# Token routing of a mixture-of-experts stage: five batches, row numbers made by TensorE

### What is the reference?

```python
x = _ln(hidden_after_attn, ln2_weight, ln2_bias).reshape(-1, H)      # N = 4096 tokens, H = 128
probs = jax.nn.softmax(x @ router_weight, axis=-1)                   # 8 experts
top_p, top_i = jax.lax.top_k(probs, 2)
top_p = top_p / jnp.sum(top_p, -1, keepdims=True)
order = jnp.argsort(top_i.reshape(-1))
...
cap = int(np.ceil(N * TOP_K / N_EXP * CAP_F))                        # 1280 rows per expert
keep = within < cap                                                  # within: rank among the expert's rows
...
act = jax.nn.gelu(jnp.einsum('ech,ehf->ecf', exp_in, moe_w1), approximate=False)
exp_out = jnp.einsum('ecf,efh->ech', act, moe_w2).reshape(N_EXP * cap, H)
weighted = exp_out * padded_probs[:, None]
moe = jnp.zeros((N, H)).at[padded_ids].add(weighted)
return hidden_after_attn + moe.reshape(S, B, H)
```

### What was edited?

There are five batches of columns (12, 8, 4, 4, 4). The first three are normed and chosen within the steps, the last two behind them. The row of the queue is now rank x 8 + expert, and TensorE makes it whole: its counting matrices hold 8 in place of 1, and a matmul with the identity brings in the expert's index or the last total of the batch before. VectorE then only picks the row by a product and a sum, for all batches; POOL does nothing but store. The experts read their chunk of the queue with a stride of 8 rows. The first pass over the logits reads them from PSUM. ScalarE norms the rows, with a scale and a shift per column; the mean and the variance come from one aggregate operation per column. The sums of products of probabilities and values are made by accumulating transposes.

```diff
-                pool.memset(before[:, :], 1.0)
+                pool.memset(before[:, :], float(E))
...
-                pool.iota(expert_base[:, :], [[CAP, E]], base=0, channel_multiplier=0,
+                pool.iota(expert_index[:, :], [[1, E]], base=0, channel_multiplier=0,
...
-                pool.memset(onesb[:, :], 1.0).then_inc(consts, 1)
+                pool.memset(onesb[:, :], float(E)).then_inc(consts, 1)
...
-            BATCH = [(0, 12), (12, 20), (20, 28), (28, 32)]
+            BATCH = [(0, 12), (12, 20), (20, 24), (24, 28), (28, 32)]
...
-            NORM = ROUTE = (11, 15, 19, 21)
-            RANK = (13, 17, 20, 22)
-            CHOOSE = (12, 16, 20, 22)
-            PLACE = (20, 22)
...
+            NORM, CHOOSE, PLACE = (10, 14, 16), (11, 15, 17), (12, 16)
...
+            by_rank = queue.rearrange("(c p a e) f -> e c p a f", c=NCH, p=P, a=CH // P)
...
             def choose(chain, m):
                 dve, (a, b) = chain.engine, BATCH[m]
-                dve.wait_ge(lg_copied, m + 1)
-                lg, marked = logits[:, a:b, :], work[0][:, a:b, :]
-                for k in range(2):
+                dve.wait_ge(lg_ps, b // 4)
+                in_psum = plog[:, 0:(b - a) * E].rearrange("p (k e) -> p k e", e=E)
+                lg, marked = logits[:, a:b, :], marked_of[:, a:b, :]
+                for k, values in enumerate((in_psum, lg)):
 
                     top, r = tops[k][:, a:b], Z2[:, a:b, FIRST] if k == 0 else second[:, a:b]
-                    chain(dve.tensor_reduce(top, lg, AX.X, ALU.max))
-                    chain(dve.tensor_tensor(marked, lg, bcast(top, 2, E), ALU.is_equal))
+                    chain(dve.tensor_reduce(top, values, AX.X, ALU.max))
+                    chain(dve.tensor_tensor(marked, values, bcast(top, 2, E), ALU.is_equal))
                     chain(dve.tensor_tensor(marked, marked, bcast(rank_of[:, :], 1, b - a), ALU.mult))
                     chain(dve.tensor_reduce(r, marked, AX.X, ALU.max))
-                    chain(dve.tensor_tensor(picks[k][:, a:b, :], marked, bcast(r, 2, E), ALU.is_equal))
                     if k == 0:
-                        chain(dve.scalar_tensor_tensor(lg, picks[0][:, a:b, :], NEG, lg, ALU.mult, ALU.add))
-                dve.tensor_tensor(picked[:, a:b, :], picks[0][:, a:b, :], picks[1][:, a:b, :], ALU.add)\
-                   .then_inc(picked_ready, 1)
+                        chain(dve.tensor_tensor(picks[:, a:b, 0, :], marked, bcast(r, 2, E), ALU.is_equal))
+                        dve.scalar_tensor_tensor(lg, picks[:, a:b, 0, :], NEG, in_psum, ALU.mult, ALU.add)\
+                           .then_inc(lg_used, 1)
+                        dve.wait_ge(lg_used, m + 1)
+                dve.tensor_tensor(picks[:, a:b, 1, :], marked, bcast(r, 2, E), ALU.is_equal).then_inc(picked_ready, 1)
                 dve.tensor_tensor(gaps[:, a:b], tops[1][:, a:b], tops[0][:, a:b], ALU.subtract).then_inc(gap, 1)
                 dve.wait_ge(picked_ready, m + 1)
-                dve.wait_ge(gap, m + 1)
 
             def find_places(chain, m):
-                engine, (a, b) = chain.engine, BATCH[m]
-                places, spare, rk = work[0][:, a:b, :], work[1][:, a:b, :], ranks[:, a:b, :]
-                engine.wait_ge(counted_before, m + 1)
-
-                engine.wait_ge(ranks_copied, m + 1)
-                chain(engine.tensor_scalar(spare, rk, float(CAP), 4.0 * E * CAP, ALU.is_ge, ALU.mult))
-                chain(engine.tensor_tensor(places, rk, spare, ALU.add))
-                chain(engine.tensor_tensor(places, places, bcast(expert_base[:, :], 1, b - a), ALU.add))
-                for k in range(2):
-                    chain(engine.tensor_tensor(spare, picks[k][:, a:b, :], places, ALU.mult))
-                    over_experts(chain, place[k][:, a:b], spare)
-                    chain(engine.tensor_copy(put_at[k][:, a:b], place[k][:, a:b]))
-                engine.sem_inc(placed, 1)
-
-                if m + 1 < BATCHES:
-                    n = (b - a) // 2
-                    chain(engine.tensor_tensor(spare[:, 0:n, :], picked[:, a:a + n, :], picked[:, a + n:b, :], ALU.add))
-                    while n > 1:
-                        folded = n // 2
-                        chain(engine.tensor_tensor(spare[:, 0:folded, :], spare[:, 0:folded, :], spare[:, n - folded:n, :],
-                                                   ALU.add))
-                        n -= folded
-                    engine.tensor_tensor(picked_before[:, :], picked_before[:, :], spare[:, 0, :], ALU.add)\
-                        .then_inc(counted_before, 1)
-                    engine.wait_ge(counted_before, m + 2)
+                dve, (a, b) = chain.engine, BATCH[m]
+                dve.wait_ge(rows_copied, m + 1)
+                chain(dve.tensor_tensor(picked_rows[:, a:b, :, :], picks[:, a:b, :, :],
+                                        bcast(rows_of[:, a:b, :], 2, 2), ALU.mult))
+                chain(dve.tensor_reduce(place[:, a:b, :], picked_rows[:, a:b, :, :], AX.X, ALU.add))
+                dve.tensor_copy(put_at[:, a:b, :], place[:, a:b, :]).then_inc(placed, 1)
...
                 def factors(m):
-                    norm_factors(ln2_chain, *BATCH[m], False)
-
-                def normalised(m):
-                    for j in range(*BATCH[m]):
-                        ins = dve.tensor_scalar(Z2[:, j, 0:D], H2[:, j, :], mean[:, j:j + 1], r0[:, j:j + 1],
-                                                ALU.subtract, ALU.mult)
-                        if j % 4 == 3:
-                            ins.then_inc(z2_ready, 1)
-
-                for i in range(LAGS):
+                    a, b = BATCH[m]
+                    for j in range(a, b):
+                        ins = dve.bn_aggr(mean_var[:, j, :], stats[:, j, :])
+                    ln2_chain(ins)
+                    ve = variances[:, 0, a:b]
+                    ln2_chain(dve.tensor_scalar(ve, mean_var[:, a:b, 1], EPS, None, ALU.add))
+                    inverse_sqrt(ln2_chain, r0[:, a:b], ve, newton[:, 0, a:b])
+                    dve.scalar_tensor_tensor(shift2[:, a:b], mean_var[:, a:b, 0], -1.0, r0[:, a:b],
+                                             ALU.mult, ALU.mult)\
+                       .then_inc(factored, 1)
+
+                for i in range(S + 2):
                     if i < S:
                         qk_product(i)
+                    due(CHOOSE, i, lambda k: choose(choice_chain, k))
+                    due(PLACE, i, lambda k: find_places(choice_chain, k))
                     due(NORM, i, statistics)
                     if 0 <= i - 3 < S:
                         pv_product(i - 3, 0)
@@ -596,11 +568,20 @@
                         centre(i - 1)
                     if 0 <= i - 3 < S:
                         pv_product(i - 3, 1)
-                    due(NORM, i, normalised)
                     if 0 <= i - 2 < S:
                         normalise(i - 2)
-                    due(CHOOSE, i, lambda k: choose(queue_chain, k))
-                    due(PLACE, i, lambda k: find_places(queue_chain, POOLED + k))
+
+                statistics(BATCHES - 2)
+                factors(BATCHES - 2)
+                pv_product(S - 1, 0)
+                pv_product(S - 1, 1)
+                find_places(choice_chain, BATCHES - 3)
+                choose(choice_chain, BATCHES - 2)
+                statistics(BATCHES - 1)
+                factors(BATCHES - 1)
+                find_places(choice_chain, BATCHES - 2)
+                choose(choice_chain, BATCHES - 1)
+                find_places(choice_chain, BATCHES - 1)
...
                     for t in range(s + 1):
                         ins = pe.matmul(pO[:, a * P:(a + 1) * P], prodV[a][:, t, :], ident[:, :],
-                                        start=(t == 0), stop=(t == s))
+                                        start=(t == 0), stop=(t == s), is_transpose=True)
...
                 def rank(m):
+                    a, b = BATCH[m]
+                    n = b - a
+                    carry = expert_index[:, :] if m == 0 else rows_of[:, a, :]
+                    if m:
+                        pe.wait_ge(rows_copied, m)
                     pe.wait_ge(picked_ready, m + 1)
-                    pe.wait_ge(counted_before, m + 1)
-                    a, b = BATCH[m]
-                    mine = picked[:, a:b, :].rearrange("p n e -> p (n e)")
-                    out_ = plog[:, P:P + (b - a) * E]
-                    pe.matmul(out_, beforeb[:, :], mine, start=True, stop=False, skip_group_check=True)
-                    for d in range(1, b - a):
-                        pe.matmul(out_[:, d * E:], onesb[:, :], mine[:, 0:(b - a - d) * E], start=False, stop=False,
+                    out_ = plog[:, P:P + (n + 1) * E].rearrange("p (n e) -> p n e", e=E)
+                    pe.matmul(out_, ident[:, :], bcast(carry, 1, n + 1), start=True, stop=False,
+                              skip_group_check=True)
+                    for k in range(2):
```

(208 more changed lines are left out.)

30 lines of the change are left out of this document (5 added, 25 removed).

### What did one profiled run look like?

The page is one execution under the profiler, slowest core; times in us unless marked ns, Lnnn a source line. Parts: engine busy times, 40 slices in busy tenths (PEclk is TensorE's granted clock), DMA queues, the critical chain, the costliest instruction groups (busy, mean ns, idle before and its releaser), DMA issues. The chain is left out here.

```text
span 1195.0 us, 23717 instructions
## 1 busy us (share of the span) xinstructions
PE 902.1 (75%) x7371; PEld 725.3 (61%) x7371; DVE 801.5 (67%) x2399; ACT 394.1 (33%) x736; POOL 472.5 (40%) x572
## 2 busy tenths in 40 slices
PE   2898979108999924669999999689797910999991
PEld 1556769107999922446666666446576810899991
DVE  5499998604555566768888887449999750455554
ACT  1733221102222202525555556573332110222220
POOL 1000078772545581324333334100018776355551
PEclk9989799558999966969999999889988955899996
DMA  8996011002322230542111111000001101232226
GB/s 148 174 236 174 1 32 42 32 24 77 107 73 84 73 141 1 167 125 57 56 54 54 55 55 30 1 1 1 1 1 39 35 28 44 57 104 76 69 71 211
DMA packets 106645, 84.01 MB, mean 70 GB/s; under 512 B 18286, under 2 KB 95830, under 8 KB 105040
## 3 DMA queue, kind: packets, MB, share of 16 engines
q1 hardware_dynamic: 88160, 66.08, 21.6%
q0 software_dynamic: 9216, 12.40, 3.3%
q10 hardware_dynamic: 9200, 4.66, 1.4%
HBM read 42.74 MB, written 46.73 MB: 75 GB/s over the span
## 5 line engine op out<-in xcount | busy, mean ns | idle before, releaser
L948 POOL DMA_INDIRECT answers<-prodQ,answer_at x160 | 155.3, 971 | 169.8 <-DVE prodQ L924 122.7
L883 ACT ACTIVATE prodQ<-pair 128x1024 f32<-128x1024 f32 x80 | 81.9, 1024 | 300.0 <-PE pair L845 300.0
L712 POOL DMA_INDIRECT queue<-Z,put_at x128 | 149.7, 1169 | 41.2 <-issue 37.8
L892 DVE TENSOR_SCALAR prodQ<-bank,lnp 128x256 f32<-128x256 f32 x80 | 43.5, 543 | 173.8 <-PE bank L834 173.8
L845 PE MATMUL pair<-prodQ 128*128 128x256 f32 x640 | 157.2, 390 | 2.8 <-DVE prodQ L892 2.1
L636 PEld LDWEIGHTS pair<-ident,prodV 128*128 128x128 f32 x1088 | 132.7, 200 | 43.4 <-DVE prodV L564 35.4
L855 PE MATMUL bank<-prodQ 128*128 128x128 f32 x1280 | 155.7, 275 | 0.0
L1131 DVE TENSOR_REDUCE kT<-bank 128x3 f32<-128x384 f32 x256 | 134.9, 552 | 30.4 <-PE bank L1123 23.8
L636 PE MATMUL pair<-ident,prodV 128*128 128x128 f32 x1088 | 143.0, 288 | 15.2 <-DVE prodV L564 15.2
L855 PEld LDWEIGHTS bank<-prodQ 128*128 128x128 f32 x1280 | 149.4, 192 | 0.1
L1369 POOL TENSOR_SCALAR_AFFINE_SELECT prodV<-prodV 128x512 f32<-128x512 f32 x128 | 81.5, 637 | 141.2 <-ACT prodV L1494 141.0
(11 more groups left out here) (210 smaller groups left out, 1745.6 us busy)
## 6 DMA issues: line engine op xcount, KB each, us to landing
queue<-blank SPq DMA_DIRECT2D x2, 5280.0 KB, 36.4
prodQ<-queue SPq DMA_DIRECT2D x80, 132.0 KB
answers<-blank SPq DMA_DIRECT2D x2, 4096.0 KB, 29.3
prodQ<-in_L_ffn_moe_w_dram SPq DMA_DIRECT2D x32, 256.0 KB, 3.1
prodQ<-q_parts SPq DMA_DIRECT2D x33, 128.0 KB
V<-answers SPq DMA_DIRECT2D x16, 256.0 KB, 6.9
kT<-answers ACTq DMA_DIRECT2D x16, 256.0 KB, 7.6
q_parts<-kT SPq DMA_DIRECT2D x16, 192.0 KB, 2.6
```

Of the source, the lines that this page charges most:

```text
L712: pool.indirect_dma_start(queue, bass.IndirectOffsetOnAxis(ap=put_at[k][:, j:j + 1], axis=0), Z2[:, j, :], None, bounds_check=E * CAP - 1, ...
L883: act.activation(hidden[q % 2].rearrange("p a b -> p (a b)"), st_ps[q % 2][:, :, :].rearrange("p a c -> p (a c)"), ACT.Gelu).then_inc(h_re ...
L948: pool.indirect_dma_start(answers, bass.IndirectOffsetOnAxis(ap=answer_at[q % NCH][:, a:a + 1], axis=0), ye[q % 2][:, a * D:(a + 1) * D], ...
```

### How long did it take before?

| | |
|---|---|
| time, median of three runs | 1201.45 us (1194.74 to 1201.71) |
| profiled execution, its own time | 1196.9 us |
| its span | 1195.0 us |
| its mean granted TensorE clock | 0.874 |
| PE busy | 902.1 us (75%) |
| DVE busy | 801.5 us (67%) |
| POOL busy | 472.5 us (40%) |
| ACT busy | 394.1 us (33%) |
| all indirect stores into the queue (128, both halves), busy | 149.7 us, 1169 ns each |
| norming of the first batch's 12 columns by DVE, second half | 3.15 us |
| choice of the first batch's experts by DVE, second half | 3.54 us |
| all indirect stores of the experts' answers (160), busy | 155.3 us, 971 ns each |

### What was predicted before the run?

POOL's 64 serial indirect stores were taken to set each half's routing end. Freeing POOL of place arithmetic and choosing sooner would end the second half's at 974 us, saving 36 us a half, 72 in both: 1129 us, between 1103 and 1165.

### What happened to the run time?

Run time went down by 2.7%.

The changed kernel takes 1167.2 us (median of 4 runs, 1165.82 to 1169.57) beside 1201.6 us of the kernel before (median of 4). The ratio is 0.9734, 95% interval 0.9698 to 0.9771: 34 us sooner, less than half of the 72 us forecast, and 2 us outside the range of 1103 to 1165.

A forecast was written before the change was run, and what follows sets the result against it.

The forecast's parts named there:

- backlog of POOL: Second half's routing before the change: everything placed at 975.28 us, last store ends at 1010.04, so the last 35 us are backlog.
- the place arithmetic ahead of and between its stores: POOL's place arithmetic, taken off by the change: 16.8 us ahead of the first store and 6.4 us in the middle.
- The first store: Second half: forecast to start at 876 us, where it began at 909.80 before.
- The experts: Behind the routing: forecast to stay bound by TensorE, though their reads come in 528-byte pieces.
- POOL's stream of stores: Second half: 64 stores from 876 us without the middle break, forecast to end at 974.
- the last batch placed well ahead of that: Second half: placed near 962 us by a shorter chain and cheaper transposing sums; 8 stores of 1.28 us end at 972.
- the end of VectorE's last products of probabilities and values: Second half: taken at 941.4 us, as before the change, as the starting point for the last batch's placing.
- the start of attention step 12: VectorE, second half: put at 870 us against 865.47 before, with norming gone, a 3.5 us choice and a logits wait added.
- The wait for the first batch's logits: VectorE ahead of step 12, second half: estimated at some 4 us.
- The 64 stores of the second half: POOL: 93.8 us without the middle break, with 4 us more for meeting a busier VectorE.
- the 2.0 us at which the prediction saw the change lose: Stores under VectorE's products stretch to 2.0 us, gaps 2.3; 64 take 147 us, about 1228 us total; slower had chance 0.04.
- The last stretch: Second half, from the last placing near 962 us to the last store's end: 8 stores of 1.28 us, ending at 972.

### Why was the prediction right in direction and too large?

**The main cause of the gain.** Before, the end of each half was set by POOL's indirect stores, which had a backlog: the last of them ended 34.8 us after VectorE had placed the last batch, that is, had worked out its rows. In the changed kernel the last store ends 15.4 us after that placing. The last placing itself came no sooner; counted from the half's first query-key product it went from 180.0 and 179.3 us to 182.9 and 183.1. That makes 16.5 and 15.5 us in the two halves. Several parts work together. With the place arithmetic moved to VectorE alone the kernel took 1195.0 us (2 us gained). With the products also summed by accumulating transposes, and the second batch's places put behind the last products, it took 1180.6 us (17 gained). The whole change takes 1167.2 us (34 gained).

**What was right.** The end of the routing was read as backlog of POOL, with the place arithmetic ahead of and between its stores. The first store comes 28 us sooner in both halves. The experts were forecast to keep their pace, and in the second half they do: from the last store to the end of the program it is 185.0 us before (1195.0 - 1010.0) and 185.3 after (1166.6 - 981.3), with reads in 528-byte pieces.

**The step that failed.** The prediction let POOL's stream of stores set the end, 178 us behind the half's first product, and had the last batch placed well ahead of that, near 962 us or 166 us behind the first product. It was placed at 183, and in the changed kernel this moment sets the end, which came at 198.5: when the sums alone were turned back into plain matmuls, the last placing came 5.7 and 7.0 us later and the end as much, while the first store stayed within 1.4 us; when the first batch was chosen a step later and the first store came 8 us later, the end moved by 1 us or less. The term at fault is the end of VectorE's last products of probabilities and values, behind which the last batches are chosen and placed. The prediction left it where it was, at 941.4 us, though it had itself put the start of attention step 12 at 870, 4.5 us later than before. They end 15.5 us later in the second half (160.9 against 145.4), with more work and waits ahead of them in VectorE's order. By its timeline these are waits for logits of 8.71 and 1.40 us; the choice of the third batch, 2.5; statistics and factors of the third and fourth batches, 3.7 and 3.6; the places of two batches, 1.6. Off went 5.1 us of norming and a wait of 1.4. That is 21.5 - 6.5 = 15.0 of the 15.5 us. It is read from the timeline; no run took these pieces out one by one. Behind the products the chain did get shorter, from 33.9 to 22.1 us, close to the 20.6 forecast (941.4 to 962), and the last placing ends up 3.8 us later than before.

**The wait for the first batch's logits was forecast at 4 us and took 8.7, and it is not only a matter of where the choice stands.** It is most of the 6 us by which the first store came later than forecast (86.1 us behind the half's first product in place of 80). The logits of the first batch hang on a relay of ScalarE and TensorE. The timeline of ScalarE in the changed kernel's first half:

```profile
108.63 4.72 ACT L729 ACTIVATE Z<-H,tiny,factors 128x128 f32<-128x128 f32 x12 [3.43 <-DVE tiny L554]
...
114.15 0.77 ACT L712 ACTIVATE stageT<-pair,lnp 128x512 f32<-128x512 f32 x1
117.83 0.78 ACT L712 ACTIVATE stageT<-pair,lnp 128x512 f32<-128x512 f32 x1 [2.92 <-PE pair L638]
121.53 0.78 ACT L712 ACTIVATE stageT<-pair,lnp 128x512 f32<-128x512 f32 x1 [2.92 <-PE pair L638]
```

And of TensorE:

```profile
116.70 1.09 PE L638 MATMUL pair<-ident,Z 128*128 128x128 f32 x4
118.66 1.88 PE L646 MATMUL pair<-Wr,stageT 128*128 128x8 f32 x8 [0.87 <-ACT stageT L712]
120.39 1.09 PE L638 MATMUL pair<-ident,Z 128*128 128x128 f32 x4
122.36 1.88 PE L646 MATMUL pair<-Wr,stageT 128*128 128x8 f32 x8 [0.87 <-ACT stageT L712]
124.09 1.95 PE L617 MATMUL pair<-ident,prodV 128*128 128x128 f32 x8
```

ScalarE norms 12 columns in 4.72 us (VectorE took 3.15 before), and then three groups of four columns go through transpose, scaling and logits at 3.7 us each, one after another through one area of PSUM, with both engines idle in turn and the sums of the products standing behind. With the first batch chosen a step later VectorE waited 8.09 us for those sums instead, and the kernel took 1165.6 us. When TensorE's transposes and logits were also put behind the sums, that wait fell to 1.04 us and the time to 1160.6 us.

**The stores.** The 64 stores of the second half with their gaps were forecast at 98 us and took 112.5 (868.82 to 981.31). They were busy for 86.9 us in place of 74.8, since more of them now meet VectorE's large products, and POOL waited three times for places, 6.5 us in all beyond its usual gap of 0.3. At 1.36 us each they stayed short of the 2.0 us at which the prediction saw the change lose. The last stretch, from the last placing to the end, was forecast at 10.2 us and is 15.4: one store of the batch before is still to come, and it lasts 4.93 us under VectorE's update of X.

**Between the halves** 3.8 us were given back (531.96 us against 528.15 from the last store of the first half to the second half's first product), which the prediction had put at nothing. From the last store to the last matmul of the first half's experts it is 2.5 us more (159.4 against 157.0). Their second group of large matmuls took almost twice as long. The window of 257 to 267 us, which begins 6.2 us behind the last store, has a granted clock of 0.61; that of 274 to 284, as far behind it in the kernel before, had 0.89. The timeline of TensorE before:

```profile
277.32 1.99 PE L845 MATMUL pair<-prodQ 128*128 128x256 f32 x8 [0.78 <-DVE prodQ L892]
```

After:

```profile
260.86 3.78 PE L861 MATMUL pair<-prodQ 128*128 128x256 f32 x8 [0.78 <-ACT prodQ L899]
```

The groups hold the same eight matmuls, so 1.8 us of the 3.8 are this one. The lower clock over the same stretch is read beside it; why it was lower, no run shows. The profiled spans differ by 28.4 us: 16.5 + 15.5 in the two halves and 0.5 ahead of the first, less 3.8 between them and 0.3 at the end. The medians differ by 34, as the profiled run of before (1196.9) lies below its median of 1201.6 and that of the changed kernel (1168.3) above its own of 1167.2.

### What carries over to other kernels?

A backlog on a side engine can be worth no more than the distance to the next limit, here the last batch's own path; ask when the last item becomes ready in the new order, and not only when the first does. Work put earlier into an in-order engine's queue moves everything behind it: sum what now stands ahead of the last large product, waits for other engines included. And when a wait is removed by reordering its consumer, look for the next thing that consumer needs from the same producer.

### What did the runs show of the hardware?

A GpSimd store that starts while a large product of VectorE runs lasts until that product is over. In the second half of the changed kernel a store ran from 884.33 to 888.82 us, and VectorE's product of two tiles in SBUF from 883.56 to 887.97; the store ended 0.85 us behind it and took 4.49 us, where an undisturbed one takes 0.98. Another ran from 899.96 to 904.50 and the product beside it from 899.22 to 903.64, 0.86 us apart. So it is with all 29 stores of this trace that started inside a single product or update longer than 0.7 us: they ended 0.84 to 1.01 us behind it. Four that started under a maximum over one tile (0.8 to 1.0 us long) took 0.98, as if alone, and so did one that had started at 883.04, just ahead of a product. The Trainium skill, SBUF — State Buffer, section "SBUF: two separate sides", calls the port pair of the two engines an exclusive lock: whichever starts first has it for its whole length, a VectorE operation with two SBUF inputs or a GpSimd operation that reads SBUF. For stores that start second the trace agrees, with the numbers above. The other way round nothing was seen to wait: the product that began at 883.56 us, while the store of 883.04 was still running, took 4.41 us, as long as the next one of its size (4.42).

Accumulating transposes summed the fp32 products with half the matmul instructions (544 for 1088). Behind the last products 32 of them took 5.00 us where 64 plain passes took 9.20, 1.84 times as fast, in windows with a granted clock of 0.70 (214 to 219 us) and 0.77 (215 to 225 us). The Trainium skill, TensorE: Matmul & The Clock Gate, section "Terms", gives transpose mode as 4 times faster for fp32; here the measured ratio decides.

With them TensorE was granted less clock. Two windows of 170 to 195 us show it (length; busy us of PE, PEld, DVE, ACT and POOL; granted clock; DMA share; GB/s). PEld is TensorE's loading of weights. The changed kernel with plain sums again:

```profile
170.00:195.00 25.00, 22.41 (x185) 20.24 (x186) 21.57 (x48) 7.91 (x20) 19.47 (x14) 0.90 0.18 57
```

The changed kernel:

```profile
170.00:195.00 25.00, 19.08 (x136) 14.92 (x135) 22.70 (x48) 8.26 (x20) 20.05 (x14) 0.77 0.19 57
```

The granted clock is 0.77 of the 2.4 GHz level on the mean against 0.90, with 19.08 us busy against 22.41. Over the whole span of the profiled executions the three kernels of this study with plain sums had 0.874, 0.880 and 0.885, and the four with transposing sums 0.855 to 0.867. Whether this comes from fewer busy instructions or from their kind was not separated.
